# Softmax without a row bound, bfloat16 weight products and a direct norm in an eight-core attention and FFN layer

### What is the reference?

```python
x = x + attn(layernorm(x));  x = x + ffn(layernorm(x))     # E = 2048

def attn(z):                                  # H = 16 heads, D = 128, M = 1024 stored patterns
    normed_q = rms_norm(z, norm_query_w)
    proj = normed_q @ W_in.T
    q = proj.reshape(B, S, H, D) @ W_q.T
    k = stored_patterns @ W_k.T
    v = stored_patterns @ W_v.T
    scores = einsum('bshd,hmd->bhsm', q * sigmoid(beta), k)
    attn_out = einsum('bhsm,hmd->bshd', softmax(scores), v)
    return rms_norm(attn_out.reshape(B, S, H * D), norm_retrieved_w) + z

def ffn(z):                                   # int8 weights, INTER = 8192
    gate = silu((z @ w_gate) * s_gate)
    up = (z @ w_up) * s_up
    return ((gate * up) @ w_down) * s_down
```

### What does the change do?

- The bound is gone: the squares and ones-matmuls of stages 2 and 3, its square root, and two of the four matmuls per key chunk in stage 4. The exponential takes the scores as they are.
- Stages 1 and 3: the float32 weights land in SBUF, GpSimd copies them to bfloat16, and TensorE works in bfloat16. The three 128x128 weights are cast by their loads. In stage 3 both PSUM targets have two buffers.
- Stage 1: the x tiles have three buffers and are loaded one round ahead.
- Stages 4 and 5: the squared sums of the attention output are no longer gathered per head (eight small squares on ScalarE), nor combined ahead of stage 5; ScalarE squares each scaled tile in stage 5 instead, and the root's factor enters by a scalar_tensor_tensor.

```diff
@@ stage 1, emit_fold(h)
-            if h >= 2:
-                wait(Ry, cT, fold_mm_val[h - 2])
+                wait(Ry, cG, win_cv[h - 2])
             dma(Ry, sW[h % 2], winf, win_d[h])
-            wait(Rt, sW[h % 2], ldv)
+            wait(Rg, sW[h % 2], ldv)
+            if h >= 2:
+                wait(Rg, cT, fold_mm_val[h - 2])
+            Rg(lambda En, winb=winb, winf=winf:
+               En.tensor_copy(winb, winf).then_inc(cG.h, 1))
+            wait(Rt, cG, tcv)
...
-                       En.matmul(PF[:, ec * 128:(ec + 1) * 128], winf[:, ec * 128:(ec + 1) * 128],
-                                 wqT32[:], start=True, stop=True))
+                       En.matmul(PF[:, ec * 128:(ec + 1) * 128], winb[:, ec * 128:(ec + 1) * 128],
+                                 wqT[:], start=True, stop=True))
@@ stage 2
-            if hc >= 1:
-                emit_qones(hc - 1, start=(hc - 1 == 0), stop=False)
...
-               En.square(qsq, qT[:, hc * 1024:(hc + 1) * 1024]).then_inc(cS.h, 1))
@@ stage 3
-        PK = PS[:, 0:1024]
-        PV = PS[:, 1024:2048]
+            PK = PS[:, (h % 2) * 1024:(h % 2) * 1024 + 1024]
+            PV = PS[:, 2048 + (h % 2) * 1024:2048 + (h % 2) * 1024 + 1024]
...
+               En.tensor_copy(pat, patf).then_inc(cG.h, 1))
...
-            if h >= 1:
-                emit_k2(h - 1)
...
-            Rs(lambda En, ksq=ksq: En.square(ksq, PK).then_inc(cS.h, 1))
@@ stage 4, scores
                        En.matmul(psb[:, half * 512:half * 512 + 512],
                                  kT[:, h * 1024 + mc * 128:h * 1024 + (mc + 1) * 128],
                                  qT[:, h * 1024 + half * 512:h * 1024 + half * 512 + 512],
-                                 start=True, stop=False))
+                                 start=True, stop=True))
...
-                       En.matmul(psb[:, half * 512:half * 512 + 512], onesrow[:],
-                                 negb[0:1, half * 512:half * 512 + 512],
-                                 start=False, stop=True))
@@ stage 4, end of a head
-            for j in range(NT):
-                Rs(lambda En, h=h, j=j, fdum=fdum:
-                   En.activation(fdum[:, j * 128:(j + 1) * 128],
-                                 pTb[:, j * 128:(j + 1) * 128], AF.Square,
-                                 accum_out=usq[:, h * NT + j:h * NT + j + 1]))
@@ stage 5
-        tpre = VC(*steps, final=cV)
...
+               En.activation(sqd, t0, AF.Square,
+                             accum_out=wrk[:, W:W + 1]).then_inc(cS.h, 1))
...
-               En.tensor_mul(t3r, t0, wrrep).then_inc(vv.h, 1))
+               En.scalar_tensor_tensor(t3r, t0, wrk[:, W + 3:W + 4], wrrep,
+                                       ALU.mult, ALU.mult).then_inc(vv.h, 1))
```

More of the change, by code:

```diff
@@ L96, in _build_nc @@
         rscol = ctx.enter_context(nc.sbuf_tensor("rscol_s", [128, 128], F32))
[L97 to L103, removed]
         AR = ctx.enter_context(nc.sbuf_tensor("arena", [128, ARENA_BYTES], U8))
@@ L131, in _build_nc @@
         O_QT = reg("qT", 98304, 32768, 2, 4)
-        O_XT = [reg("xt0", 131072, 8192, 1, 1), reg("xt1", 139264, 8192, 1, 1)]
+        O_XT = [reg("xt0", 131072, 8192, 1, 1), reg("xt1", 139264, 8192, 1, 1),
+                reg("xt2", 98304, 8192, 1, 1)]
         O_NQS = [reg("nqs0", 147456, 4096, 1, 1), reg("nqs1", 151552, 4096, 1, 1)]
@@ L169, in _build_nc @@
         sems = {}
-        for name in ["sA0", "sA1", "sB0", "sB1", "sB2", "sB3", "sC0", "sC1",
+        for name in ["sA0", "sA1", "sA2", "sB0", "sB1", "sB2", "sB3", "sC0", "sC1",
                      "sW0", "sW1", "sW2", "dX0", "dX1", "dSo0", "dSo1",
@@ L174, in _build_nc @@
             sems[name] = Sem(ctx.enter_context(nc.semaphore(name)))
-        sA = [sems["sA0"], sems["sA1"]]
+        sA = [sems["sA0"], sems["sA1"], sems["sA2"]]
         sW = [sems["sW0"], sems["sW1"], sems["sW2"]]
@@ L248, in _build_nc @@
         dma(Ry, dC, beta_s[:], beta_d)
-        dma(Ry, dC, wqT32[:], wqT_d)
-        dma(Ry, dC, wkT32[:], wkT_d)
-        dma(Ry, dC, wvT32[:], wvT_d)
+        dma(Rg, dG, wqT[:], wqT_d)
+        dma(Rg, dG, wkT[:], wkT_d)
+        dma(Rg, dG, wvT[:], wvT_d)
         dc_consts = dC.n
@@ L281, in _build_nc @@
         fold_evac_val = [None] * H
+        win_cv = [None] * H
         def emit_fold(h):
+            winb = bfv(O_WIN[h % 2], 2048)
             winf = f32v(O_WINF[h % 2], 2048)
             if h >= 2:
-                wait(Ry, cT, fold_mm_val[h - 2])
+                wait(Ry, cG, win_cv[h - 2])
             dma(Ry, sW[h % 2], winf, win_d[h])
             ldv = sW[h % 2].n
-            wait(Rt, sW[h % 2], ldv)
+            wait(Rg, sW[h % 2], ldv)
+            if h >= 2:
+                wait(Rg, cT, fold_mm_val[h - 2])
+            tcv = cG.tick()
+            Rg(lambda En, winb=winb, winf=winf:
+               En.tensor_copy(winb, winf).then_inc(cG.h, 1))
+            win_cv[h] = tcv
+            wait(Rt, cG, tcv)
             if h >= 1:
@@ L294, in emit_fold @@
                     t1 = cT.tick()
-                    Rt(lambda En, winf=winf, ec=ec:
-                       En.matmul(PF[:, ec * 128:(ec + 1) * 128], winf[:, ec * 128:(ec + 1) * 128],
-                                 wqT32[:], start=True, stop=True).then_inc(cT.h, 1))
-                else:
-                    Rt(lambda En, winf=winf, ec=ec:
-                       En.matmul(PF[:, ec * 128:(ec + 1) * 128], winf[:, ec * 128:(ec + 1) * 128],
-                                 wqT32[:], start=True, stop=True))
+                    Rt(lambda En, winb=winb, ec=ec:
+                       En.matmul(PF[:, ec * 128:(ec + 1) * 128], winb[:, ec * 128:(ec + 1) * 128],
+                                 wqT[:], start=True, stop=True).then_inc(cT.h, 1))
+                else:
+                    Rt(lambda En, winb=winb, ec=ec:
+                       En.matmul(PF[:, ec * 128:(ec + 1) * 128], winb[:, ec * 128:(ec + 1) * 128],
+                                 wqT[:], start=True, stop=True))
             fold_mm_val[h] = t1
@@ L310, in B_load @@
         def B_load(j):
[L311 to L315, removed]
+            xt = f32v(O_XT[j % 3], 2048)
+            if j >= 3:
+                wait(Ry, cS, nq_pass_val[j - 3])
+            dma(Ry, sA[j % 3], xt, x_d[j])
+            b_ld_val[j] = sA[j % 3].n
         def B_S1(j):
-            xt = f32v(O_XT[j % 2], 2048)
+            xt = f32v(O_XT[j % 3], 2048)
             xsq = f32v(O_XSQD, 2048)
             W = 32 + j * 16
-            wait(Rs, sA[j % 2], b_ld_val[j])
+            wait(Rs, sA[j % 3], b_ld_val[j])
             if j >= 2:
@@ L330, in B_V1 @@
         def B_V1(j):
-            xt = f32v(O_XT[j % 2], 2048)
+            xt = f32v(O_XT[j % 3], 2048)
             W = 32 + j * 16
             wait(Rv, cS, b_sq_val[j])
-            wait(Rv, sA[j % 2], b_ld_val[j])
+            wait(Rv, sA[j % 3], b_ld_val[j])
             chain1_val[j] = VC(
@@ L412, in _build_nc @@
         b_sum_val = [None] * NT
+        B_load(0)
         for k in range(NT + 2):
@@ L418, in _build_nc @@
                 emit_fold(2 * k + 1)
-                B_load(k)
+                if k + 1 < NT:
+                    B_load(k + 1)
                 B_S1(k)
@@ L433, in _build_nc @@
         q_evac_val = [None] * H
[L434 to L452, removed]
         for hc in range(H):
@@ L456, in _build_nc @@
             if hc >= 2:
-                wait(Rt, cS, q_sq_val[hc - 2])
+                wait(Rt, cS, q_evac_val[hc - 2])
             for half in range(2):
@@ L499, in _build_nc @@
         e_mm_val = [None] * H
+        e_kevac_val = [None] * H
         e_evac_val = [None] * H
-        e_sq_val = [None] * H
-        kmax_val = [None] * H
-        k2_val = [None] * H
-        PK = PS[:, 0:1024]
-        PV = PS[:, 1024:2048]
[L506 to L510, removed]
-            if h >= 1:
-                wait(Rt, cV, kmax_val[h - 1])
+        pat_cv = [None] * H
+        for h in range(H):
+            pat = bfv(O_PAT[h % 2], 1024)
+            patf = f32v(O_PATF[h % 2], 1024)
+            PK = PS[:, (h % 2) * 1024:(h % 2) * 1024 + 1024]
+            PV = PS[:, 2048 + (h % 2) * 1024:2048 + (h % 2) * 1024 + 1024]
+            if h >= 2:
+                wait(Ry, cG, pat_cv[h - 2])
+            dma(Ry, sW[h % 2], patf, patT_d[h])
+            ldv = sW[h % 2].n
+            wait(Rg, sW[h % 2], ldv)
+            if h >= 2:
+                wait(Rg, cT, e_mm_val[h - 2])
+            tcv = cG.tick()
+            Rg(lambda En, pat=pat, patf=patf:
+               En.tensor_copy(pat, patf).then_inc(cG.h, 1))
+            pat_cv[h] = tcv
+            wait(Rt, cG, tcv)
+            if h >= 2:
+                wait(Rt, cS, e_kevac_val[h - 2])
@@ L513, in emit_k2 @@
             for half in range(2):
                 if half == 1:
[L515 to L519, removed]
-                else:
-                    Rt(lambda En, ksq=ksq, half=half:
```

(162 more changed lines are left out.)

### What did one profiled run look like?

The page is one execution under the profiler, slowest core; times in us unless marked ns, Lnnn a source line. Parts: engine busy times, 40 slices in busy tenths (PEclk is TensorE's granted clock), DMA queues, the critical chain, the costliest instruction groups (busy, mean ns, idle before and its releaser), DMA issues.

```text
span 2535.8 us, 22441 instructions; the slowest of 8 cores (2477.5 to 2535.8 us)
## 1 busy us (share of the span) xinstructions
PE 2153.5 (85%) x9225; PEld 954.7 (38%) x9225; DVE 237.7 (9%) x452; ACT 725.0 (29%) x943; POOL 102.5 (4%) x196
## 2 busy tenths in 40 slices
PE   4548966999999993139999999999999798989896
PEld 4433433322222221114444444444444343434342
DVE  1110011000000003640000000000000001010101
ACT  3563234333333333431111111111111232222220
POOL 0000000000000000000000000000000001010101
PEclk8769988555555556559999999999999999999898
DMA  5410021000000002322122221212212212121311
GB/s 177 161 67 1 1 83 50 0 0 1 0 1 0 1 0 83 133 100 83 67 83 75 75 83 67 83 69 81 83 67 83 83 54 83 50 88 47 93 35 50
DMA packets 42379, 154.89 MB, mean 61 GB/s; under 512 B 5797, under 2 KB 6182, under 8 KB 36902
## 3 DMA queue, kind: packets, MB, share of 16 engines
q0 software_dynamic: 23552, 83.90, 9.6%
q1 hardware_dynamic: 18726, 69.55, 8.6%
HBM read 103.10 MB, written 16.78 MB: 47 GB/s over the span
## 4 chain that ended last, share of the span: by engine, by line
PE 82%; ACT 7%; DVE 4%; issue 3%; DMA 2%; SPq 0%; POOL 0%; DVEq 0%; ACTq 0%; POOLq 0%
PE PS L974 17%; PE PS L989 17%; PE PS L1114 16%; PE PS L635 5%; PE PS L606 4%; PE PS L470 4%; PE PS L621 4%; PE PS L300 3%; PE PS L647 3%; PE PS L642 3%; DMA out<-arena 2%; PE PS L543 1%; PE PS L673 1%; PE PS L555 1%; DVE arena L829 1%
## 5 line engine op out<-in xcount | busy, mean ns | idle before, releaser
L1114 PE MATMUL PS<-arena 128*128 128x512 bf16 x1956 | 451.6, 386 | 41.5 <-DVE arena L1053 31.9
L974 PE MATMUL PS<-arena 128*128 128x512 bf16 x2048 | 453.9, 380 | 5.4 <-DMA arena<-wu 5.4
L989 PE MATMUL PS<-arena 128*128 128x512 bf16 x1984 | 438.7, 379 | 0.0
L1114 PEld LDWEIGHTS PS<-arena 128*128 128x128 bf16 x1956 | 193.3, 99 | 284.5 <-issue 61.9
L974 PEld LDWEIGHTS PS<-arena 128*128 128x128 bf16 x2048 | 200.5, 98 | 248.2 <-issue 7.5
L989 PEld LDWEIGHTS PS<-arena 128*128 128x128 bf16 x1984 | 194.3, 98 | 233.9
L998 ACT ACTIVATE arena<-PS,sgc_s 128x1024 bf16<-128x1024 f32 x64 | 71.3, 1114 | 735.5 <-PE PS L983 735.5
L1081 ACT ACTIVATE arena<-arena 128x2048 bf16<-128x2048 int8 x64 | 121.8, 1909 | 337.9 <-PE PS L1103 329.4
L653 ACT ACTIVATE arena<-PS 128x1024 bf16<-128x1024 f32 x128 | 131.8, 1032 | 261.6 <-PE PS L642 261.6
L635 PE MATMUL PS<-arena 128*128 128x512 bf16 x256 | 154.0, 602 | 0.3 <-PE PS L215 0.3
L606 PE MATMUL PS<-arena,onemat_s 128*128 128x512 bf16 x256 | 123.4, 582 | 3.6 <-ACT arena L653 2.7
(11 more groups left out here) (133 smaller groups left out, 1154.5 us busy)
## 6 DMA issues: line engine op xcount, KB each, us to landing
arena<-wg POOLq DMA_DIRECT2D x64, 512.0 KB, 3.4
arena<-wu POOLq DMA_DIRECT2D x64, 512.0 KB, 4.2
arena<-win SPq DMA_DIRECT2D x16, 1024.0 KB, 6.0
arena<-x SPq DMA_DIRECT2D x16, 1024.0 KB, 6.9
arena<-wd SPq DMA_DIRECT2D x64, 256.0 KB, 2.6
arena<-patT SPq DMA_DIRECT2D x16, 512.0 KB, 3.6
x1sp<-arena SPq DMA_DIRECT2D x8, 1024.0 KB, 4.8
arena<-x1sp POOLq DMA_DIRECT2D x32, 256.0 KB, 4.3
```

Source lines behind the costliest of these rows:

```text
L974: En.matmul(PG[:, half * 512:half * 512 + 512], wgb[:, hc * 128:(hc + 1) * 128], x1nT3[:, hc, half * 512:half * 512 + 512], start=(hc == 0 ...
L989: En.matmul(PU2[:, half * 512:half * 512 + 512], wub[:, hc * 128:(hc + 1) * 128], x1nT3[:, hc, half * 512:half * 512 + 512], start=(hc == ...
L1114: En.matmul(PS[:, j * 512:(j + 1) * 512], fuse3[:, ic, j * 128:(j + 1) * 128], wdb[:, c * 512:(c + 1) * 512], start=(ic == 0), stop=(ic == ...
```

### How long did it take before?

| | before |
|---|---|
| time, median of 2 runs | 2585.83 us (2528.89 to 2642.78) |
| profiled execution, own time | 2537.33 us |
| its span, slowest core | 2535.8 us |
| spans of the eight cores | 2477.5 to 2535.8 us |
| mean granted TensorE clock | 0.841 (slowest core) |
| TensorE busy | 2153.5 us, 85% |
| ScalarE busy | 725.0 us, 29% |
| VectorE busy | 237.7 us, 9% |
| GpSimd busy | 102.5 us, 4% |

### What happened to the run time?

Faster: a run takes 13.0% less time than it did.

| | before | after |
|---|---|---|
| time, median of all runs | 2533.2 us (2519.9 to 2871.34, 10 runs) | 2207.87 us (2199.26 to 2496.45, 11 runs) |
| ratio to before | 1 | 0.8704, 95% interval 0.8669 to 0.8739 |
| spans of the eight cores | 2477.5 to 2535.8 us | 2167.9 to 2196.1 us |

The kernel takes 13.0% less time. In some runs the cores of one die keep a lower clock and take longer; the ratios and intervals here compare the other runs alone (four of each kernel of the experiments, but one of the kernel with the one-row matmuls put back, in three more of whose runs the cores of one die spanned 2339.7 to 2419.5 us).

The account below looks back on a forecast made before the run. Attention was taken to be bound by TensorE at a low clock. 2537 less 250 (attention), 80 (folding, keys and values) and 9 (query) gave about 2200 us, between 2120 and 2290.

Parts of the forecast that it names:

- The step on their own time: Attention: without the bound matmuls each of 128 chunks loses at least 1.3 us, 170 us at an unchanged clock.
- The step on the clock: Attention: full-height matmuls throughout hold TensorE's upper clock level for most of a head; if it stays low, 2280 us total.
- The step on the head: Attention: chunk limited at about 1.45 us, a head 18 to 19 us instead of 34, about 250 us over 16 heads.
- The step on folding: Folding, 198 us: bfloat16 and double PSUM buffers save 40 us, loads and GpSimd casts then setting the pace.
- The step on keys and values: Keys and values, about 110 us: bfloat16 and double PSUM buffers save 40 us, loads and GpSimd casts then setting the pace.
- The query stage: Query stage: saves 9 us.
- The norm stage: Retrieved norm: loses its preamble and gains a square per tile, net zero.
- The way to end slower: Folding, keys and values: GpSimd casts over 11 us per 1024 columns eat the gain, 2570 us; chance of slower 0.02.

### Why was the prediction right?

The prediction was 2200 us, and 2207.87 us were measured. The main cause is the attention stage, and in it the one-row matmuls that added the softmax bound: they cost their own time and they kept TensorE at its lower clock. Putting two of them per chunk of 128 keys back into the new kernel took it to 2415.8 us, with 497 us in attention (median of the cores) instead of 284 and a granted clock of 0.60 instead of 0.83; putting back two matmuls of all 128 rows instead gave 2231.91 us, 315 us and 0.90.

**The step on their own time** (at an unchanged clock each chunk loses at least 1.3 us, 170 us in all) is right as the price at the lower level: there a chunk with them takes 3.85 us, and the six matmuls that stay are six times 0.43. At the upper level the price is 0.85 us (2.14 less six times 0.215). Part of the price is not columns. Beside a one-row matmul the next one starts 0.32 us later at the upper level, and 0.54 at the lower, against 0.22 and 0.43 between full-height ones, so a chunk of eight takes 2.14 us with them and 1.72 without.

**The step on the clock** (full-height matmuls throughout should hold the upper level for most of a head) came out right, and the two kernels with matmuls put back show it. Their attention stages differ by 182 us (497 less 315). The longer distance between starts explains 128 times 0.42, or 54 us; the other 128 us go with the clock. It is not that TensorE had too little to do: with one-row matmuls it was busy 495 of 519 us at 0.60, while the old kernel with nothing but these matmuls left out was busy 275 of 345 us at 0.77. The Trainium skill, page "TensorE: Matmul & The Clock Gate", section "What's actually happening", says that "the default state is throttled, and activity releases the throttle". By that sentence alone the busier run should have had the higher clock, so the trace agrees only if a one-row matmul, with the pause beside it, counts for less than the busy time that the profile gives it. Which of the two it is was not separated. The pauses are 0.43 of the 3.85 us of a chunk, a smaller share than the 70 of 345 us in which the old kernel without these matmuls stood still, which speaks for the rows; heights between 1 and 128 were not tried.

What the prediction gave as its evidence for this step was read wrongly, and there its success is luck. It put the clock of 1.00 near a head's end down to the eight full-height matmuls that follow one another there. In the trace of the old kernel those eight run from 493.24 us on, but the clock had risen by 489 us, behind a one-row matmul (the pair of matmuls at 486.08 takes 1.06 us, the pair at 489.40 takes 0.59), and two more chunks with one-row matmuls ran at the upper level. What lets it rise there is open.

**The step on the head** (a chunk of 1.27 us of matmuls, limited at 1.45 us by an exponential and its handshakes; 18 to 19 us for a head instead of 34; 250 us in all) measured 1.36 us, 18.3 us and 246 us on the slowest cores, 221 us between the medians of the cores. The limit is as forecast: ScalarE takes 1.02 us for an exponential and waits 0.27 or 0.40 us for the next scores. The 7 us set aside in each head for its end and a cold restart measured 7.4 us (18.3 less eight times 1.36). The lowered clock after a head's end is there as well: 0.61 in one window of 5 us, then 1.00.

**What the sum did not name** is why the head got so short: the eight small squares at its end had to go too. With the one-row matmuls alone removed from the old kernel it took 2361.15 us, 56% of the gain, and a head about 21.5 us. The squares stand on ScalarE ahead of the next head's first exponentials. Four kernels show when that matters, by the median of the cores in attention: with one-row matmuls 505 us with the squares (the old kernel) and 497 without (the new one with one-row matmuls put back), which the spread of the cores covers; without one-row matmuls 335 us with the squares and 284 without. TensorE's waits for exponentials say the same: 2.7 us with both and 3.1 with one-row matmuls alone, 45.2 with the squares alone, 17.7 with neither. So the squares cost almost nothing at the old pace, and 51 us at the new one.

**The step on folding** (40 us) measured 40.4 us, but its reason was only half right: loads and GpSimd casts were to set the pace, and they do so only at the start. After that ScalarE has most of the chain of waits, as one round of 14.4 us in the new kernel shows (its longest pieces; two heads are folded and one token tile is normed in it):

```profile
63.13 1.56 issue
64.69 1.99 ACT arena L330 x2
67.88 2.10 ACT arena L383
70.23 1.76 PE PS L401 x15
72.19 1.48 ACT arena L411
73.97 1.88 ACT arena L311
```

The x tiles loaded ahead were not what shortened it, as far as the chains show: no wait for x stood among the longest pieces of the old kernel's chain either. The fold's 15 matmuls there took 3.59 us at their best in float32 and take 1.76 us in bfloat16.

**The step on keys and values** is a term that was sized too small: 40 us forecast, 62.7 us measured (105.9 to 43.2). A head takes 2.7 us instead of 5.97. The forecast counted bfloat16 and the second pair of PSUM buffers, and left out the work of the bound in this stage, which went as well: the square of the keys held 0.92 us of each head's part of the old chain of waits, 15 us in all, and from the start of the last key matmul to the first score the old kernel took 10.7 us, the bound's end included, where the new one takes 3.6. Together that is 22 us, about what the forecast lacked. This is read from the chains; the parts were not tried one by one. In the new kernel loads and ScalarE alternate as what a head waits for.

**The query stage** was put at 9 us and gave 7.8. **The norm stage** was put at zero and lost 7.1 us: its rounds went from 15.8 to 18.1 us with the square, which eight times is 18 us, and the preamble that went did not make up for it. **The FFN** is the same code and took 10.2 us more on the slowest core, most of it in its last part (530.0 to 538.9 us from the last gate matmul; over the cores 528.6 to 530.8 before, 533.7 to 538.9 after). There TensorE waited 40.0 us for VectorE instead of 31.9, and VectorE 36.2 us for output stores instead of 28.5; why the stores landed later is open.

**The way to end slower** (casts of over 11 us per 1024 columns) was far off: GpSimd took 1.04 us for them. Nor do its own terms reach 2570 us: 530 us in place of 305 lose 225, and with the 259 us gained in attention and the query stage that ends at about 2503.

```profile
278.68 1.04 POOL L489 CAST arena<-arena 128x1024 bf16<-128x1024 f32 x1 [0.60 <-DMA arena<-patT]
```

So the mechanism was right, and that the total was met so closely is luck: 23 us too little for keys and values nearly cancel 17 us of loss in the norm and FFN stages, for which nothing had been set aside, and 5 us that attention and the query stage fell short.

### What carries over to other kernels?

A bias added by a matmul of one row is not cheap because it does little arithmetic: here it took as many columns as a full one, a longer distance to the next start, and the clock of every matmul around it. Read the granted clock of a stage before pricing what is removed from it, and check in the timeline what ran just before the clock rose. After TensorE gets faster, look at what ScalarE does between two groups of its exponentials: 2 us of side work per head, hidden before, became 3.2 us of span.

### What did the runs show that was not expected?

- TensorE busy without a break for 8.00 us at a granted clock of 0.50, with one-row matmuls in every chunk.
- A kernel that does more arithmetic (all 128 rows in place of one) is faster by 184 us (2231.91 against 2415.8 us).
- With one-row matmuls the clock still rises now and then, mostly toward a head's end, and not on every core alike: attention took 471.5 to 533.5 us over the cores of the old kernel, and 268.7 to 287.4 us in the new one. Most of the old spread of the cores (58 us) lies there.
- GpSimd casts float32 to bfloat16 at 1.04 us for 128x1024, 1.89 us for 128x2048, about as fast as ScalarE evicts such a tile (1.02 us).
